# Long convolution by transforms: TensorE adds up the products of every second frequency class instead of VectorE

## The chip, the cores and the metric

One Trainium2 chip, one core. The metric is the device time of one execution in microseconds (us). TensorE does the matrix products (PE in the rows of the profile, PEld its weight loads), VectorE is DVE, ScalarE is ACT, GpSimd is POOL, and SyncE (SP) issues transfers.

## The reference, cut to what matters

The program is a decoder of two layers over `x` of shape (2, 1024, 256). Its first mixer is a Hyena operator: two long convolutions, one after the other, each followed by a product with a gate. This is the part that the change touches.

```python
n_fft = 2 * L                                   # L = 1024
for n in range(ORDER):                          # ORDER = 2
    v_fft = jnp.fft.rfft(v, n=n_fft, axis=-1)
    h_fft = jnp.fft.rfft(h[n], n=n_fft, axis=-1)
    y = jnp.fft.irfft(v_fft * h_fft, n=n_fft, axis=-1)[..., :L]
    v = y * x[:, n]
return v.transpose(0, 2, 1) @ w_out.T + b_out
```

After it come attention over a context, a slot mixer, an attention in chunks, a second attention over the context and a layer of experts. The change doesn't touch those.

## The kernel before, in words

The convolution runs in `hyena_convolve`, the second block of the program. The transform of length 2048 is split into eight classes of frequencies; a class has 128 frequencies, its own forward matrix `FW[:, c]` and its own inverse matrix `IV[:, c]`. Everything is float32 and 512 wide (batch times channels). The classes are worked on in four pairs, in the order `ORDER` with `classes(n)`; each pair has a first class (i = 0) and a second class (i = 1). There are three rounds of four pairs of forward transforms: the filters (before the part of interest), then the signal of the first convolution (`o = 0`), then that of the second (`o = 1`).

For pair number s of a convolution the work passes between the engines like this:

- `spread` (VectorE; lines 437 to 479) makes the inputs of the forward transforms of a pair in buffer `U`, two buffers in turn.
- `forward` (TensorE): `complex_product`, four matmuls for each class, lines 748 to 751, rows `PS<-X,FW`. Results of the first class are in PSUM banks 0 and 1, of the second in banks 2 and 3. It waits for the products of the pair before, class by class, because these read the same banks.
- `multiply` (VectorE): for each class three instructions form the four real products of the spectrum with the filter's spectrum `HS`. Line 842 makes the two with the filter's real part at once (128x1024), line 844 one product with its sign turned and line 846 the last one (128x512 each). All go to buffer `T[:, i]`, which has four slots for each class. Then line 850 "joins": slots 0 and 1 plus slots 2 and 3, 128x1024, once for each class. There is one `T` for each class, so the products of a class wait until the inverse transform of the same class of the pair before has been computed (`inverses`).
- `inverse` (TensorE): `complex_product` again, four matmuls for each class on the joined `T`, rows `PS<-cv_t,IV`, into banks 4 and 5 for the first class and 6 and 7 for the second. The first class waits for `joined` and for `held` of the pair before; the second for `joined` and `sums` of the pair before, since `sum_pair` reads banks 6 and 7.
- `hold` (ScalarE, line 803) copies the inverse of the first class out of PSUM; `sum_pair` (VectorE, line 859, two instructions) combines it with that of the second class; `combine` (lines 869 and 872) and `gather` (lines 880 and 887) build the time signal out of the pairs; `update` (line 894) multiplies by the gate.

Nothing reorders instructions: each engine runs its own list in program order. TensorE's list for one convolution is, with F for forward and I for inverse, a and b for the first and second class of a pair: F0a F0b F1a F1b I0a I0b F2a F2b I1a I1b F3a F3b I2a I2b I3a I3b. VectorE's list is written out at the end of the block: spread 0 and 1, multiply 0, spread 2, multiply 1, spread 3, sum_pair 0, multiply 2, sum_pair 1, combine, multiply 3, sum_pair 2, gather, sum_pair 3, combine, gather, update. The second convolution needs the updated signal of the first, and the output projection that of the second.

Of the kernel before, what the change touches and what calls it, by code (L numbers as in the profile page):

```python
# [22 lines left out]
ALU = mybir.AluOpType  # L23
# [221 lines left out]
def warm_up(t, m, bank, rhs, count=WARM_UPS):  # L245


    for _ in range(count):
        t.matmul(m.PS[:, bank, :], m.ident[:, :], rhs, start=True, stop=True)  # L249
# [455 lines left out]
def hyena_convolve(nc, d, m):  # L705
# [3 lines left out]
    U, OD, GS, T = cv.U, cv.OD, cv.GS, cv.T  # L709
# [12 lines left out]
    with ExitStack() as scope:  # L722
        sem = lambda n: new_semaphore(nc, m, f"cv_{n}")
        sb = lambda n, shape: scope.enter_context(nc.sbuf_tensor(f"cv_{n}", shape, F32))
        FW, IV = m.FW, m.IV
# [3 lines left out]
        kept, products, joined, inverses, held, sums, combined, started, added = (  # L729
            sem(n) for n in ("kept", "products", "joined", "inverses", "held", "sums", "combined", "started", "added"))  # L730
# [3 lines left out]
        with nc.Block(no_gpsimd_drain=True) as block:  # L734
            @block.sync
            def _(sp):
                load(sp, m.w_hyena_out)
                sp.wait_ge(spectra, 2 * PAIRS * (ORDERS + 1))
                x = d["x"].rearrange("(i p) d -> p i d", p=P)
                for g in range(GROUPS):  # L740
                    sp.dma_start(m.X[:, 4 * g:4 * g + 4, :], x[:, 4 * g:4 * g + 4, :]).then_inc(m.x_loaded[g], 16)

            @block.tensor
            def _(t):
                def complex_product(bank, M, c, re, im, sign):

                    plus, minus = (1, 2) if sign > 0 else (2, 1)
                    t.matmul(m.PS[:, bank, :], M[:, c, 0, :], re, start=True, stop=False)
                    t.matmul(m.PS[:, bank, :], M[:, c, minus, :], im, start=False, stop=True)
                    t.matmul(m.PS[:, bank + 1, :], M[:, c, 0, :], im, start=True, stop=False)  # L750
                    return t.matmul(m.PS[:, bank + 1, :], M[:, c, plus, :], re, start=False, stop=True)  # L751

                def forward(n):
                    for i, c in enumerate(classes(n)):
                        t.wait_ge(halves, 2 * n + 2)
                        if 0 < n <= PAIRS:
                            t.wait_ge(kept, 4 * n - 2 + 2 * i)
                        elif n > PAIRS:
                            t.wait_ge(products, 6 * (n - PAIRS) - 3 + 3 * i)
                        re, im = U(n)[:, 2 * i, :], U(n)[:, 3 - 2 * i, :]  # L760
                        complex_product(2 * i, FW, c, re, im, -1 if i else 1).then_inc(spectra, 1)

                def inverse(r):
                    for i, c in enumerate(classes(r)):
                        t.wait_ge(joined, 2 * r + i + 1)
                        if r >= 1 and i == 0:
                            t.wait_ge(held, 2 * r)
                        elif r >= 1:
                            t.wait_ge(sums, 2 * r)
                        complex_product(4 + 2 * i, IV, c, T[:, i, 0, :], T[:, i, 1, :], 1 if i else -1).then_inc(inverses, 1)  # L770

                t.wait_ge(m.transforms_loaded, 32)
                for n in range(PAIRS):
                    forward(n)
                for o in range(ORDERS):
                    if o:
                        t.wait_ge(products, 6 * PAIRS * o)
                        t.wait_ge(cv.mixed, 4 * (o + 1) + 4)
                        warm_up(t, m, 0, m.FW[:, 0:2, 0:2, :])
                    for s in range(PAIRS + 1):  # L780
                        if s < PAIRS:
                            forward(PAIRS * (o + 1) + s)
                        if s >= 1:
                            inverse(PAIRS * o + s - 1)
                t.wait_ge(products, 6 * PAIRS * ORDERS)
                t.wait_ge(added, PER_ORDER * ORDERS)
                warm_up(t, m, 0, m.FW[:, 0:2, 0:2, :])
# [41 lines left out]
            def _(v):  # L829
                def multiply(r):  # L830

                    o = r // PAIRS
                    if r == 0:
                        v.wait_ge(kept, 4 * PAIRS)
                    for i, c in enumerate(classes(r)):
                        v.wait_ge(spectra, 2 * (PAIRS + r) + i + 1)
                        if r >= 1:
                            v.wait_ge(inverses, 2 * r - 1 + i)
                        re, im = (HS[:, c, z, o * D:(o + 1) * D].unsqueeze(1) for z in range(2))
                        both = lambda x: x.rearrange("p r (b n) -> p (r b) n", b=B)  # L840
                        one = lambda x: x.rearrange("p (b n) -> p b n", b=B)
                        v.tensor_tensor(both(T[:, i, 0:2, :]), both(m.PS[:, 2 * i:2 * i + 2, :]),
                                        re.to_broadcast([P, 2 * B, D]), ALU.mult).then_inc(products, 1)
                        v.scalar_tensor_tensor(one(T[:, i, 2, :]), one(m.PS[:, 2 * i + 1, :]), -1.0, im.to_broadcast([P, B, D]),
                                               ALU.mult, ALU.mult).then_inc(products, 1)
                        v.tensor_tensor(one(T[:, i, 3, :]), one(m.PS[:, 2 * i, :]), im.to_broadcast([P, B, D]),
                                        ALU.mult).then_inc(products, 1)
                    for i in range(2):
                        v.wait_ge(products, 6 * r + 3 * i + 3)
                        v.tensor_tensor(T[:, i, 0:2, :], T[:, i, 0:2, :], T[:, i, 2:4, :], ALU.add).then_inc(joined, 1)  # L850

                def sum_pair(r):

# [49 lines left out]
                for o in range(ORDERS):  # L903
                    at = PAIRS * (o + 1)
                    mix_evens(v, m, cv, o + 1)
                    start_evens(v, m, cv, o + 1)
                    spread(at)
                    spread(at + 1)
                    r = PAIRS * o
                    multiply(r)  # L910
                    spread(at + 2)
                    multiply(r + 1)
                    spread(at + 3)
                    sum_pair(r)
                    multiply(r + 2)
                    sum_pair(r + 1)
                    combine(2 * o)
                    multiply(r + 3)
                    sum_pair(r + 2)
                    gather(2 * o)  # L920
                    sum_pair(r + 3)
                    combine(2 * o + 1)
                    gather(2 * o + 1)
                    update(o)
# [1568 lines left out]
```

## Time and profile before

| | |
|---|---|
| runs | 1011.22, 1019.96, 1017.65 us |
| median | 1017.65 us |
| profiled execution | 1009.31 us, its span 1007.3 us |
| mean granted TensorE clock over the span | 0.912 |
| busy over the span | PE 812.1 us (81%), DVE 667.5 us (66%), ACT 409.1 us (41%), POOL 286.0 us (28%) |

The span is the time from the first to the last instruction; the profiled execution took 2.0 us more than its span. It lies 8.3 us below the median of the other runs, which differ among themselves by 8.7 us. Shares over the whole span say little here, since the convolution is one of many stages; the rows further down are from that stage.

### The profile page before, as it was taken

How to read it: one execution, taken by the hardware profiler on the slowest of the kernel's cores; microseconds unless marked ns; L12 is line 12 of the kernel's file. 1: busy time of each engine (PE TensorE's matmuls, PEld its weight loads, DVE VectorE, ACT ScalarE, POOL GpSimd, SP SyncE). 2: the span in 40 equal slices, each digit the busy share in tenths (PEclk: the TensorE clock that was granted, in tenths of full speed). 3: DMA queues.
4: the chain of work that ended last, by engine and by line, in shares of the span. 5: the costliest groups of instructions: out<-in, count | busy, mean ns of one | idle time of the engine just before them, and what ended most of it. 6: DMA issues, size and time to landing. Idle time of an engine off the chain costs nothing. (4 is left out here: it accounts for less than half of the span.)

```text
span 1007.3 us, 13065 instructions
## 1 busy us (share of the span) xinstructions
PE 812.1 (81%) x3469; PEld 561.8 (56%) x3469; DVE 667.5 (66%) x1564; ACT 409.1 (41%) x962; POOL 286.0 (28%) x262
## 2 busy tenths in 40 slices
PE   7785979807982877865985878999989999999982
PEld 2343433303331764633543665688868888888851
DVE  4888499999998765847698585574325433335666
ACT  5463320210020545424002434256646666666653
POOL 0620000000001300210156201677727700027774
PEclk9797989857985998979997999999999999999996
DMA  7000000000020061000999093378758755668865
GB/s 275 1 0 6 10 0 1 0 0 0 1 84 16 17 183 47 1 0 1 326 408 366 29 401 127 114 225 258 252 164 271 236 161 165 161 186 267 264 176 157
DMA packets 88958, 134.88 MB, mean 134 GB/s; under 512 B 14104, under 2 KB 72280, under 8 KB 87610
## 3 DMA queue, kind: packets, MB, share of 16 engines
q1 hardware_dynamic: 51938, 83.66, 25.4%
q0 software_dynamic: 9216, 25.18, 8.0%
q10 hardware_dynamic: 27736, 25.22, 7.3%
q8 instruction: 33, 0.54, 0.3%
q14 instruction: 35, 0.29, 0.1%
HBM read 68.87 MB, written 65.14 MB: 133 GB/s over the span
## 5 line engine op out<-in xcount | busy, mean ns | idle before, releaser
L2066 PE MATMUL PS<-EW,ex_xgT 128*128 x756 | 195.8, 382 | 0.7 <-ACT ex_xgT L2132 0.4
L2303 DVE TENSOR_TENSOR IV<-IV,PS 128x128 f32<-128x128 f32 x189 | 54.6, 289 | 145.4 <-ACT IV L2138 141.3
L2066 PEld LDWEIGHTS PS<-EW,ex_xgT 128*128 128x128 f32 x756 | 129.5, 191 | 11.3 <-issue 1.3
L1928 POOL DMA_INDIRECT sorted<-X,ex_row x96 | 98.2, 1023 | 80.0 <-DVE ex_row L2226 51.3
L2079 PE MATMUL PS<-EW,IV 128*128 x378 | 113.1, 381 | 0.2 <-DVE IV L2309 0.2
L2132 ACT ACTIVATE ex_xgT<-PS 128x256 f32<-128x256 f32 x189 | 72.5, 384 | 90.7 <-ACT zeros L2144 84.3
L1936 POOL DMA_INDIRECT IV<-outputs,ex_row x64 | 62.5, 976 | 111.4 <-DMA outputs<-zeros 91.7
L2144 ACT ACTIVATE zeros<-PS 128x256 f32<-128x256 f32 x189 | 72.6, 384 | 29.5 <-PE PS L2079 28.8
L947 POOL TENSOR_TENSOR X<-X,ho_bias 128x512 f32<-128x512 f32 x8 | 9.8, 1267 | 257.4 <-POOLq L734 257.4
L2079 PEld LDWEIGHTS PS<-EW,IV 128*128 128x128 f32 x378 | 71.9, 191 | 10.8 <-issue 1.1
L2051 PE MATMUL PS<-ident,ex_xg 128*128 128x128 f32 x378 | 72.4, 274 | 4.9 <-DMA ex_xg<-sorted 4.3
L2309 DVE COPY IV<-PS 128x128 f32<-128x128 f32 x189 | 54.8, 290 | 24.9 <-PE PS L2073 24.2
L2051 PEld LDWEIGHTS PS<-ident,ex_xg 128*128 128x128 f32 x378 | 53.2, 141 | 24.3 <-DMA ex_xg<-sorted 4.7
L2138 ACT ACTIVATE IV<-PS 128x128 f32<-128x128 f32 x189 | 52.4, 277 | 5.6 <-PE PS L2066 5.6
L2073 PE MATMUL PS<-ident,IV 128*128 128x128 f32 x189 | 51.7, 273 | 0.0
L803 ACT ACTIVATE cv_z<-PS 128x512 f32<-128x512 f32 x16 | 8.7, 594 | 100.6 <-PE PS L751 71.0
L331 PE MATMUL PS<-ident,X 128*128 128x128 f32 x160 | 23.8, 279 | 27.5 <-DVE X L309 15.9
L249 PE MATMUL PS<-FW,ident 128*128 128x512 f32 x12 | 11.3, 1094 | 42.8 <-DVE cv_sums L450 24.2
L561 PE MATMUL PS<-XT,pj_w 128*128 128x512 f32 x96 | 45.8, 633 | 0.0
L661 DVE SCALAR_TENSOR_TENSOR pj_taps<-pj_padded,cols,pj_taps 128x2048 f32<-128x2048 f32 x12 | 40.6, 3386 | 6.8 <-ACT pj_taps L641 6.6
L285 DVE TENSOR_TENSOR X<-PS,X 128x512 f32<-128x512 f32 x40 | 27.2, 681 | 22.6 <-PE PS L1749 8.3
L1936 POOL DMA_INDIRECT FW<-outputs,ex_row x32 | 31.3, 978 | 25.8 <-DMA outputs<-zeros 16.3
(385 smaller groups left out, 1619.3 us busy)
## 6 DMA issues: line engine op xcount, KB each, us to landing
ex_xg<-sorted SPq DMA_DIRECT2D x189, 128.0 KB
outputs<-zeros ACTq DMA_DIRECT2D x189, 128.0 KB
sorted<-zeros SPq DMA_DIRECT2D x2, 6656.0 KB, 40.4
EW<-in_experts SPq DMA_DIRECT2D x8, 1536.0 KB, 21.1
sorted<-zeros SPq DMA_DIRECT2D x1, 11776.0 KB, 48.3
XT<-in_xT SPq DMA_DIRECT2D x4, 512.0 KB, 8.6
X<-in_x SPq DMA_DIRECT2D x4, 512.0 KB, 5.4
out<-X SPq DMA_DIRECT2D x4, 512.0 KB, 3.4
```

What stands on the lines that cost most here:

```text
L561: ins = t.matmul(m.PS[:, n % 4, :], W[:, k, c * P:(c + 1) * P], m.XT[:, k, g * BANK:(g + 1) * BANK], start=k == 0, stop=k == KD - 1)
L1928: pool.indirect_dma_start(m.sorted[b][:, :], bass.IndirectOffsetOnAxis(ap=row[:, i, k:k + 1], axis=0), m.X[:, i, :], None).then_inc(spread ...
L1936: pool.indirect_dma_start(yg(n), None, m.outputs[b][:, :], bass.IndirectOffsetOnAxis(ap=row[:, i, k:k + 1], axis=0)).then_inc(fetched[n % ...
L2051: ins = t.transpose(m.PS[:, XB + j % 2, k * P:(k + 1) * P], XG[:, j % RING, k * P:(k + 1) * P], m.ident[:, :])
L2066: ins = t.matmul(m.PS[:, GB + j % 2, 0:D], XGT[:, j % 2, k, :], weights_of(j, k * D), start=k == 0, stop=k == KD - 1)
L2073: t.transpose(m.PS[:, TB + j % 2, 0:P], HG[:, j % 2, :], m.ident[:, :]).then_inc(h_turned, 1)
L2079: t.matmul(m.PS[:, DB + j % 2, 0:D], HGT[:, j % 2, :], weights_of(j, 2 * D), start=True, stop=True).then_inc(downed, 1)
L2132: a.activation(XGT[:, j % 2, :, :], m.PS[:, j % 2, 0:KD * P].rearrange("p (k t) -> p k t", k=KD), ACT.Copy).then_inc(x_ready, 1)
L2138: a.activation(SG[:, j % 2, :], m.PS[:, 2 + j % 2, 0:P], ACT.Silu).then_inc(silued, 1)
L2144: a.activation(Y[:, j % STORES, :], m.PS[:, 6 + j % 2, 0:D], ACT.Copy).then_inc(y_ready, 1)
L2303: v.tensor_tensor(HG[:, j % 2, :], SG[:, j % 2, :], m.PS[:, 2 + j % 2, P:2 * P], ALU.mult).then_inc(h_ready, 1)
L2309: v.tensor_copy(HGT[:, j % 2, :], m.PS[:, 4 + j % 2, 0:P]).then_inc(hT_ready, 1)
```

## The change

The sum of the products is a linear step ahead of a linear transform, so it can be done in the accumulation of the matmuls: the inverse of (slot 0 + slot 2) is the inverse of slot 0 plus the inverse of slot 2. The change does that for the second class of each pair: eight matmuls on the four unjoined slots instead of four on the two joined ones. The first class is still joined by VectorE, and its join now stands right behind its own three products, ahead of the products of the second class. The inverse of the second class waits for `products` instead of `joined`.

```diff
                 def inverse(r):
                     for i, c in enumerate(classes(r)):
-                        t.wait_ge(joined, 2 * r + i + 1)
+                        if i == 0:
+                            t.wait_ge(joined, r + 1)
+                        else:
+                            t.wait_ge(products, 6 * r + 6)
                         if r >= 1 and i == 0:
                             t.wait_ge(held, 2 * r)
                         elif r >= 1:
                             t.wait_ge(sums, 2 * r)
-                        complex_product(4 + 2 * i, IV, c, T[:, i, 0, :], T[:, i, 1, :], 1 if i else -1).then_inc(inverses, 1)
+                        if i == 0:
+                            complex_product(4, IV, c, T[:, 0, 0, :], T[:, 0, 1, :], -1).then_inc(inverses, 1)
+                            continue
+                        rr, ir, ii, ri = (T[:, 1, n, :] for n in range(4))
+                        for n, (plane, x) in enumerate(((0, rr), (0, ii), (2, ri), (2, ir))):
+                            t.matmul(m.PS[:, 6, :], IV[:, c, plane, :], x, start=n == 0, stop=n == 3)
+                        for n, (plane, x) in enumerate(((0, ri), (0, ir), (1, rr), (1, ii))):
+                            ins = t.matmul(m.PS[:, 7, :], IV[:, c, plane, :], x, start=n == 0, stop=n == 3)
+                        ins.then_inc(inverses, 1)
...
-                    for i in range(2):
-                        v.wait_ge(products, 6 * r + 3 * i + 3)
-                        v.tensor_tensor(T[:, i, 0:2, :], T[:, i, 0:2, :], T[:, i, 2:4, :], ALU.add).then_inc(joined, 1)
+                        if i == 0:
+                            v.wait_ge(products, 6 * r + 3)
+                            v.tensor_tensor(T[:, 0, 0:2, :], T[:, 0, 0:2, :], T[:, 0, 2:4, :], ALU.add).then_inc(joined, 1)
```

TensorE's list at the inverse of a pair (the second pair of the first convolution), before. Line 748 starts a `complex_product`; the names on the right are the tile written and those read.

```order
L748 MATMUL PS<-cv_t,IV 128x512 [waits cv_held,cv_joined]
L749 MATMUL PS<-cv_t,IV 128x512
L750 MATMUL PS<-cv_t,IV 128x512
L751 MATMUL PS<-cv_t,IV 128x512
L748 MATMUL PS<-cv_t,IV 128x512 [waits cv_sums,cv_joined]
L749 MATMUL PS<-cv_t,IV 128x512
L750 MATMUL PS<-cv_t,IV 128x512
L751 MATMUL PS<-cv_t,IV 128x512
```

The same place in the changed kernel, where lines 778 and 780 are the new matmuls.

```order
L748 MATMUL PS<-cv_t,IV 128x512 [waits cv_held,cv_joined]
L749 MATMUL PS<-cv_t,IV 128x512
L750 MATMUL PS<-cv_t,IV 128x512
L751 MATMUL PS<-cv_t,IV 128x512
L778 MATMUL PS<-cv_t,IV 128x512 [waits cv_sums,cv_products]
L778 MATMUL PS<-cv_t,IV 128x512 x3
L780 MATMUL PS<-cv_t,IV 128x512 x4
```

The second class has eight matmuls where it had four; the places around it in the list are unchanged. VectorE's list at `multiply` (the first pair of the first convolution), before:

```order
L842 TENSOR_TENSOR cv_t<-PS,cv_hs 128x1024 [waits cv_spectra,cv_kept]
L844 SCALAR_TENSOR_TENSOR cv_t<-PS,cv_hs 128x512
L846 TENSOR_TENSOR cv_t<-PS,cv_hs 128x512
L842 TENSOR_TENSOR cv_t<-PS,cv_hs 128x1024 [waits cv_spectra]
L844 SCALAR_TENSOR_TENSOR cv_t<-PS,cv_hs 128x512
L846 TENSOR_TENSOR cv_t<-PS,cv_hs 128x512
L850 TENSOR_TENSOR cv_t<-cv_t 128x1024 [waits cv_products] x2
L437 TENSOR_TENSOR X<-cv_sums 128x1024 [waits cv_spectra,cv_mixed]
```

And VectorE's list at the same place in the changed kernel, where lines 853, 855, 857 and 861 are the former 842, 844, 846 and 850:

```order
L853 TENSOR_TENSOR cv_t<-PS,cv_hs 128x1024 [waits cv_spectra,cv_kept]
L855 SCALAR_TENSOR_TENSOR cv_t<-PS,cv_hs 128x512
L857 TENSOR_TENSOR cv_t<-PS,cv_hs 128x512
L861 TENSOR_TENSOR cv_t<-cv_t 128x1024 [waits cv_products]
L853 TENSOR_TENSOR cv_t<-PS,cv_hs 128x1024 [waits cv_spectra]
L855 SCALAR_TENSOR_TENSOR cv_t<-PS,cv_hs 128x512
L857 TENSOR_TENSOR cv_t<-PS,cv_hs 128x512
L437 TENSOR_TENSOR X<-cv_sums 128x1024 [waits cv_spectra,cv_mixed]
```

One join of two is gone, and the other has moved up behind the products of the first class.

## Rows read from the trace of the kernel before

**Rows 1.** Busy time by stretch: engines with counts, granted clock (PEclk), DMA

```profile
142.00:194.00 52.00, 45.95 (x106) 19.60 (x105) 48.25 (x56) 7.53 (x14) 0.00 (x0) 0.98 0.00 0
194.00:200.00 6.00, 5.99 (x8) 2.57 (x9) 6.00 (x8) 0.00 (x0) 0.00 (x0) 0.58 0.00 1
```

**Rows 2.** Waits by releaser in 90 to 330 us: total, times, longest

```profile
PE PS L748 <- DVE cv_t L850: 8.1, 2, 4.1
PE PS L748 <- DVE cv_q L859: 2.4, 2, 1.2
PE PS L748 <- DVE cv_t L846: 1.7, 2, 0.8
```

**Rows 3.** TensorE in order of time, first convolution: start, duration, line, [idle before]

```profile
142.68 1.02 PE L748 MATMUL PS<-X,FW 128*128 128x512 f32 x2
...
156.41 1.02 PE L748 MATMUL PS<-cv_t,IV 128*128 128x512 f32 x2
...
158.98 1.02 PE L751 MATMUL PS<-cv_t,IV 128*128 128x512 f32 x2
160.85 1.10 PE L748 MATMUL PS<-X,FW 128*128 128x512 f32 x2 [0.85 <-DVE cv_t L846]
161.79 1.02 PE L749 MATMUL PS<-X,FW 128*128 128x512 f32 x2
...
170.37 1.02 PE L751 MATMUL PS<-cv_t,IV 128*128 128x512 f32 x2
172.57 1.10 PE L748 MATMUL PS<-cv_t,IV 128*128 128x512 f32 x2 [1.18 <-DVE cv_q L859]
...
188.95 1.02 PE L751 MATMUL PS<-cv_t,IV 128*128 128x512 f32 x2
194.01 2.08 PE L748 MATMUL PS<-cv_t,IV 128*128 128x512 f32 x2 [4.04 <-DVE cv_t L850]
...
200.06 1.02 PE L748 MATMUL PS<-cv_t,IV 128*128 128x512 f32 x2
...
202.64 1.02 PE L751 MATMUL PS<-cv_t,IV 128*128 128x512 f32 x2
```

**Rows 4.** VectorE in order of time, first convolution

```profile
144.68 0.68 DVE L846 TENSOR_TENSOR cv_t<-PS,cv_hs 128x512 f32<-128x512 f32 x1
146.31 1.23 DVE L842 TENSOR_TENSOR cv_t<-PS,cv_hs 128x1024 f32<-128x1024 f32 x1 [0.94 <-PE PS L751]
148.65 2.35 DVE L850 TENSOR_TENSOR cv_t<-cv_t 128x1024 f32<-128x1024 f32 x2
150.91 1.22 DVE L437 TENSOR_TENSOR X<-cv_sums 128x1024 f32<-128x1024 f32 x1
...
158.29 1.22 DVE L842 TENSOR_TENSOR cv_t<-PS,cv_hs 128x1024 f32<-128x1024 f32 x1
...
165.22 1.22 DVE L437 TENSOR_TENSOR X<-cv_sums 128x1024 f32<-128x1024 f32 x1
...
170.08 2.34 DVE L859 TENSOR_TENSOR cv_q<-cv_z,PS 128x1024 f32<-128x1024 f32 x2
172.34 1.22 DVE L842 TENSOR_TENSOR cv_t<-PS,cv_hs 128x1024 f32<-128x1024 f32 x1
...
203.75 2.35 DVE L859 TENSOR_TENSOR cv_q<-cv_z,PS 128x1024 f32<-128x1024 f32 x2 [2.18 <-issue]
```

**Rows 5.** TensorE in order of time at 352, and three warm-up matmuls (line 249) that share one stationary operand

```profile
352.57 0.63 PE L331 MATMUL PS<-ident,X 128*128 128x128 f32 x4 [1.52 <-DVE X L309]
...
428.51 2.74 PE L249 MATMUL PS<-AT,ident 128*128 128x512 f32 x6
```

**Rows 6.** TensorE in order of time, end of the second convolution

```profile
288.06 1.02 PE L751 MATMUL PS<-cv_t,IV 128*128 128x512 f32 x2
293.15 2.07 PE L748 MATMUL PS<-cv_t,IV 128*128 128x512 f32 x2 [4.07 <-DVE cv_t L850]
...
299.12 1.02 PE L748 MATMUL PS<-cv_t,IV 128*128 128x512 f32 x2
```

## The prediction, made before the change was run

> **What bounds the kernel now.** I read the busy time by stretch first, to see which engine the convolution leans on. It seems to lean on both: from 142 to 194 us VectorE is busy 48.25 of 52 us and TensorE 45.95 [rows 1]. Shares that close don't say which of two engines ends the stage, so the next view is the waits. TensorE waits for VectorE three times in each convolution: 0.85 us ahead of F2a for products, 1.18 us ahead of I1b for the sums, and 4.04 us ahead of I3a for the joins [rows 2, 3]. The reader should add what follows the long wait: behind it the granted clock is 0.58 against 0.98 before (2.4 GHz is full, 1.2 GHz half) [rows 1], and the four matmuls of I3a take from 194.01 to 200.06, 6.05 us [rows 3]. The stage ends with sum_pair 3 on VectorE, which waits for I3b: last matmul at 202.64, plus 1.02, and line 859 starts at 203.75 [rows 3, 4]. From there to the next convolution only VectorE and ScalarE work on a fixed list. So the time of a convolution moves by just what the start of sum_pair 3 moves by, and that start is TensorE's list plus its gaps.
>
> **The price of a matmul.** A 128x512 matmul call shows as a row of two records. From 142.68 to 158.98 are 19 steps without a gap: 16.30 / 19 = 0.858 us a call [rows 3]. Four take 3.43, eight 6.86. After a gap the first one takes 0.08 more (160.85 to 161.79) [rows 3]. The added matmuls have the same shape, so no bound from elsewhere is needed.
>
> **What is added.** Four matmuls for each pair, four pairs: 16 x 0.858 = 13.73 us for each convolution, all on TensorE.
>
> **What is removed.** One join for each pair on VectorE. Two joins take 148.65 to 150.91, so one is 1.13 us [rows 4]. The join that stays must now wait for the product issued right before it; from the end of line 846 at 145.36 it starts, I take it, 0.06 later, where back-to-back instructions overlap by 0.08, so it gives back some 0.14. Net about 1.0 us for each pair, 8 us of VectorE time in all. None of it counts by itself: it counts only where TensorE waits for VectorE.
>
> **The sum, as a walk through the first convolution.** I keep each engine's list and durations from the rows and put in the waits. Up to I0a TensorE is not changed: F0, F1 and I0a run without a gap and I0b starts at 156.41 [rows 3]; the join and the products of pair 0 are done well before they are needed.
> - VectorE: the join starts at 145.42 and ends its slot at 146.56, where the products of the second class start (146.31 before). They end their slot 2.34 later at 148.90, 2.0 earlier than the 150.91 of before. spread 2 takes 158.29 - 150.91 = 7.38 [rows 4], to 156.28.
> - Now a wait stands in the way that wasn't there: the products of multiply 1 overwrite `T`, so their first class waits for I0a (one step before 156.41, complete 1.02 later, 156.57) and their second for I0b, which takes 6.86 from 156.41 and is complete at 163.43. The second class starts at 163.54 (160.62 before). The gain of 2 us is gone, and queued behind it are spread 3 and sum_pair 0.
> - TensorE: F2 starts at 163.27 straight behind I0b, with no gap, since the first-class products are long done. F2 to 170.14, I1a to 173.57. VectorE ends multiply 1 at 165.88, spread 3 (170.08 - 165.22 = 4.86) at 170.74, sum_pair 0 (2.26; 2.34 with its end) at 173.08; with 0.15 from its end to the matmul (172.42 to 172.57) I1b could start at 173.23 [rows 3, 4]. TensorE comes to it at 173.57: no gap, by a margin of 0.34.
> - I1b to 180.43, F3 to 187.29, I2a to 190.73, I2b to 197.59. VectorE has multiply 2 done at 183.0 and sum_pair 1 at 185.3: no gap. I3a runs from 197.59 to 201.02, warm, where before it started at 194.01 and cold.
> - I3b waits for sum_pair 2, which stands behind the second-class products of multiply 3, which wait for I2b: 197.75 + 0.11 + 2.33 + 2.34 + 0.15 = 202.68. A gap of 1.66 us, the one new wait.
> - I3b takes 6.94, its last result is there at 209.78 and sum_pair 3 starts at 209.88, against 203.75: **6.1 us later**.
>
> The same as a balance: added 13.73; removed gaps (start less the previous start less 0.858, with the slow restart) of 1.01 + 0.08, 1.34 + 0.08 and 4.20, and the slow matmuls of I3a, 6.05 - 3.43 = 2.62, together 9.33; the new gap 1.66 + 0.08. That is 13.73 - 9.33 + 1.74 = 6.14. In the second convolution the short gaps are the same [rows 2], the long one is 293.15 - 288.92 = 4.23 and I3a takes 5.97 [rows 6], so 13.73 - 9.28 + 1.74 = 6.19. **In all +12.3 us.** From 0.91 to 1.00 of TensorE's time in the stage would be work: it is the engine that the stage is bound by, and work was moved onto it. Behind the convolution all is paced by its result (X is reloaded behind F3 of the second convolution, some 40 us before it is needed), so I let nothing swallow the shift.
>
> The profiled execution of before, 1009.31 us (span 1007.3), would become 1021.6. It lies 8.3 below the median, so against the median of the runs the forecast is 1017.65 + 12.3 = **1030.0 us**, 1.2% slower.
>
> **A rule weighed against the rows.** Three warm-up matmuls that share a stationary operand take 2.74 us for six records [rows 5]. A record is 1.02 - 0.43 = 0.59 long, so (2.74 - 0.59) / 5 = 0.43 us from one to the next, half of 0.858: the same as where the operand changes. The Trainium skill, in TensorE: Matmul & The Clock Gate, Step-by-step, says that weights are loaded apart so that one load may serve many matmuls. In the new code each stationary plane is used twice in a row, so by that rule one might hope for cheaper seconds; this trace doesn't agree. The same page, Back-to-back issue gap, has 131 ns a matmul of 512 columns in a sustained stream and 216 ns by its formula for a single one; with the four passes of true FP32 (FP8 and Floating Point Precision) an estimate is 0.52 or 0.86 us a call. The sum would be 16 x 0.52 = 8.4 by the one and 13.8 by the other; the trace has the second.
>
> **Rivals.**
> - *VectorE is the bound after all.* It is 93% busy in the stage and TensorE waits for it, not the other way, in the long gaps. If each pair gave back its 1.0 us, the time would be 1017.65 - 8.2 = 1009.5. Against: 13.73 us of matmuls must fit into 9.3 us of gaps, which they can't. Chance 0.03.
> - *The second matmul on one stationary plane is cheap.* This is the case that is not slower: of the eight matmuls of a second class four follow one with the same plane, 16 in a convolution. If each came 0.43 us sooner, 6.9 us would go, and the change is 6.15 - 6.9 = -0.7 for each convolution, 1016.2 us. It decides from a saving of 0.38 us apiece on. Against: the warm-up rows above. Chance 0.04.
> - *The new gap cools TensorE.* If the clock fell to half during the 1.66 us ahead of I3b, four of its matmuls would take some 2.6 more, as I3a does now: +5.2, 1035.2 us. Against: 1.18 us leave the pace as it is [rows 3], and after 1.52 us four 128x128 matmuls take 0.63 us, at full pace [rows 5]; for: 4.04 us do cool it. Chance 0.08.
> - *Part of the shift is swallowed downstream*, by a transfer that paces a later stage whatever the convolution does. I find none, but I haven't followed all 1007 us. Up to half: 1024. Chance 0.07.
>
> **How the numbers follow.** The forecast has 0.78. Small margins (0.34 us ahead of I1b, waits for the join) give it +10 to +15, and two medians of three runs that scatter over 8.7 us move it by 3 or so. The range 1021 to 1037 takes in the swallowed and the cooled case and leaves out the two others and the tails. A change below about 1% (10 us) can't be told from none here. The forecast, at 12.3, lies only just beyond, so about a fifth of its chance counts as within 1%: slower 0.78 x 0.8 + 0.08 + 0.02 = 0.73, faster 0.03, the rest 0.24 within.
>
> **What the profile after would show.** If right: eight rows of the second class without gaps at 0.86; multiply's second class waiting some 3.3 us three times in each convolution for the inverse; no slow I3a and no half clock there; one TensorE gap of some 1.5 us ahead of I3b; sum_pair 3 of the first convolution near 209.9 and 6.1 us later relative to F0a in both. If wrong: matmuls of the second class at another pace than 0.86, the long gap ahead of I3a still there, half clock in I3b, or a stage behind the convolution that is shorter than before.

## The result and the profile after

| | before | after |
|---|---|---|
| median, all runs of the first comparison | 1014.43 us (1007.47 to 1019.96, 4 runs) | 1029.92 us (1029.80 to 1032.28, 4 runs) |
| the same kernels, later, in more rounds | 1008.95 us (11 runs) | 1024.30 us (1022.80 to 1033.99, 6 runs) |
| profiled execution, its span | 1009.31, 1007.3 us | 1029.97, 1028.0 us |

The change makes the kernel slower: the ratio is 1.0182, interval (95%) 1.0128 to 1.0235, and in the later comparison 1.0163, interval 1.0130 to 1.0197. The forecast was 1.2%.

The busy time by stretch after, from TensorE's second step in the stage to the place where the long wait was before. Columns: length, PE, PEld, DVE, ACT, POOL busy with counts, granted clock, DMA share, GB/s.

```profile
142.00:194.00 52.00, 52.00 (x122) 22.99 (x121) 42.43 (x49) 5.01 (x11) 0.00 (x0) 1.00 0.00 0
```

Against [rows 1] TensorE has gone from 45.95 to 52.00 busy of 52.00 us, at full clock, and VectorE from 48.25 to 42.43. The waits in the stage, after:

```profile
DVE cv_t L853 <- PE PS L780: 19.1, 6, 3.2
PE PS L778 <- DVE cv_q L870: 3.0, 2, 1.5
```

All three waits of [rows 2] are gone. TensorE has one in each convolution, 1.5 us ahead of I3b for the sums (line 870 is the former 859), and VectorE has three a convolution for the eight-matmul inverse, 3.2 us each, as written down. TensorE in order of time after, which answers to [rows 3] (line 778 and 780 are the two groups of four):

```profile
156.71 3.60 PE L778 MATMUL PS<-cv_t,IV 128*128 128x512 f32 x8
160.14 3.60 PE L780 MATMUL PS<-cv_t,IV 128*128 128x512 f32 x8
163.57 1.02 PE L748 MATMUL PS<-X,FW 128*128 128x512 f32 x2
...
197.91 1.02 PE L748 MATMUL PS<-cv_t,IV 128*128 128x512 f32 x2
...
200.48 1.02 PE L751 MATMUL PS<-cv_t,IV 128*128 128x512 f32 x2
203.00 3.67 PE L778 MATMUL PS<-cv_t,IV 128*128 128x512 f32 x8 [1.50 <-DVE cv_q L870]
206.51 3.60 PE L780 MATMUL PS<-cv_t,IV 128*128 128x512 f32 x8
```

Eight calls take 163.57 - 156.71 = 6.86 us, so 0.858 each; F2 follows with no gap; I3a runs from 197.91, warm. VectorE after, which answers to [rows 4]:

```profile
146.84 1.22 DVE L853 TENSOR_TENSOR cv_t<-PS,cv_hs 128x1024 f32<-128x1024 f32 x1
...
149.17 1.22 DVE L437 TENSOR_TENSOR X<-cv_sums 128x1024 f32<-128x1024 f32 x1
...
163.84 1.23 DVE L853 TENSOR_TENSOR cv_t<-PS,cv_hs 128x1024 f32<-128x1024 f32 x1 [3.19 <-PE PS L780]
...
171.03 2.34 DVE L870 TENSOR_TENSOR cv_q<-cv_z,PS 128x1024 f32<-128x1024 f32 x2
...
210.56 2.35 DVE L870 TENSOR_TENSOR cv_q<-cv_z,PS 128x1024 f32<-128x1024 f32 x2 [3.49 <-issue]
```

Nearly everything stands 0.31 us later than in the walk, since F0a starts at 137.57 instead of 137.26. Spread 2 starts at 149.17 (149.17 - 0.31 = 148.86, the walk had 148.90), the second-class products of pair 1 at 163.84 (walk 163.54 + 0.31), sum_pair 3 at 210.56 (walk 209.88 + 0.31 = 210.19). The stretch from the start of F0a to that of sum_pair 3 was 66.49 and 66.33 us in the two convolutions and is 72.99 and 72.67: **+12.84 us**, for 12.3 forecast.

But the span grew by 20.7. The rest is behind the convolution. The next two rows are, before and after, the stretch from the first matmul of the output projection to the first expert matmul (line 2051):

```profile
326.50:655.40 328.90, 257.21 (x1189) 178.50 (x1188) 224.67 (x723) 115.84 (x230) 81.68 (x70) 0.92 0.41 156
```

```profile
339.20:679.50 340.30, 268.53 (x1189) 186.65 (x1190) 224.69 (x723) 115.74 (x230) 83.38 (x72) 0.89 0.40 151
```

The same 1189 matmul records need 268.5 instead of 257.2 us, VectorE's and ScalarE's work is the same to 0.1, and the granted clock is 0.89 instead of 0.92. TensorE's 11.3 us more are all but the whole of the 11.4 us by which the stretch is longer. The experts behind it take 348.5 instead of 351.9. The balance is 0.3 + 12.8 - 0.5 (convolution to projection) + 11.4 - 3.4 = 20.6. Behind the convolution that is 7.5 us more. I had not foreseen this part, and half of the experiments are on it.

### The profile page after: what moved, and what is told of

The parts are those of the page before. It is cut to its first block and busy times, and to the rows that moved or that the text cites. A ratio compares the mean times of both kernels' runs of the same rounds, so it can differ in the third digit from the quotient of the medians.

```text
span 1028.0 us, 13185 instructions
## 1 busy us (share of the span) xinstructions
PE 842.8 (82%) x3533; PEld 578.9 (56%) x3533; DVE 660.0 (64%) x1556; ACT 408.9 (40%) x962; POOL 285.2 (28%) x262
## 5 line engine op out<-in xcount | busy, mean ns | idle before, releaser
L331 PE MATMUL PS<-ident,X 128*128 128x128 f32 x160 | 26.2, 298 | 27.4 <-DVE X L309 16.4
L331 PEld LDWEIGHTS PS<-ident,X 128*128 128x128 f32 x160 | 19.4, 153 | 36.7 <-DVE X L309 35.5
```

## The experiments

In each table row "stretch" is F0a to sum_pair 3, first and second convolution; "middle" is the output projection to the first expert matmul; all from one profiled execution.

| kernel | stretch, us | middle, us | span, us |
|---|---|---|---|
| before | 66.49, 66.33 | 328.9 | 1007.3 |
| e4_before_again | 66.56, 66.36 | 328.8 | 1008.1 |
| after | 72.99, 72.67 | 340.3 | 1028.0 |
| e5_after_again | 72.98, 72.68 | 338.3 | 1028.2 |
| e1_reorder | 62.91, 62.81 | 329.4 | 1000.4 |
| e2_late_join | 77.82, 78.51 | 340.0 | 1039.0 |
| e3_double_inverse | 79.43, 79.99 | 329.4 | 1034.1 |
| e6_alternate | 72.71, 72.54 | 334.7 | 1023.5 |
| e8_last_pair | 64.62, 65.35 | 336.1 | 1011.8 |
| e12_pool_join | 64.75, 63.61 | 330.1 | 1002.7 |
| e7_delay | 66.46, 66.34 | 343.6 | 1032.6 |
| e9_delay_twice | 66.56, 66.35 | 331.0 | 1036.3 |
| e10_after_delay | 73.00, 72.68 | 330.7 | 1036.0 |
| e11_delay_small | 65.35, 66.69 | 338.1 | 1016.4 |

A stretch begins with calls at half pace, and what these lose differs by up to 0.9 us. In e8_last_pair the first calls of F0a lose 2.5 us by it in the second convolution and 1.7 in the first, which is the difference between its two stretches. So a few tenths between two kernels mean nothing here.

**e1_reorder: the order without the matmuls.**

```diff
-                    for i in range(2):
-                        v.wait_ge(products, 6 * r + 3 * i + 3)
-                        v.tensor_tensor(T[:, i, 0:2, :], ...).then_inc(joined, 1)
+                        v.wait_ge(products, 6 * r + 3 * i + 3)
+                        v.tensor_tensor(T[:, i, 0:2, :], ...).then_inc(joined, 1)
```

(The two lines move into the loop over the classes.)

> The change of order alone: both joins stay on VectorE, each right behind its own three products; TensorE has its 64 matmuls for each convolution as before. Measured by the stretch from the start of F0a to the start of sum_pair 3, which is 66.49 and 66.33 us in the kernel before, 72.99 and 72.67 in the changed one. Theory (TensorE's list plus its gaps decides): I3a no longer waits for the whole of multiply 3, its gap falls from 4.2 to about 1.0 us and stays at full clock, I3b gets a gap of about 2.3, and the stretch is 3.6 us shorter, 62.8; -7.3 us in all, ratio 0.993. Rival (VectorE's total work decides): its list is as long as before, so no difference, 66.4.

Measured: 1002.29 us against 1009.37, ratio 0.9927, interval 0.9913 to 0.9941; stretch 62.91 and 62.81. TensorE of this kernel at the last pair:

```profile
187.87 1.02 PE L751 MATMUL PS<-cv_t,IV 128*128 128x512 f32 x2
189.72 1.13 PE L748 MATMUL PS<-cv_t,IV 128*128 128x512 f32 x2 [0.83 <-DVE cv_t L849]
...
192.40 1.02 PE L751 MATMUL PS<-cv_t,IV 128*128 128x512 f32 x2
195.66 1.10 PE L748 MATMUL PS<-cv_t,IV 128*128 128x512 f32 x2 [2.24 <-DVE cv_q L858]
```

The 4.04 us ahead of I3a have become 0.83, at full clock (190.68 - 189.72 = 0.96 for the first call), and there is the gap ahead of I3b. VectorE has the same instructions; only what TensorE waits for changed place. The rival is out. This kernel is faster than both.

**e2_late_join: the matmuls without the order.** The join of the first class goes back behind the products of both classes (it moves out of the loop again).

> The changed kernel with the join of the first class back behind the products of both classes: TensorE's eight matmuls without the new order. Theory: the last gap ahead of I3a comes back with 3.9 us and with it the half clock, and the stretch from F0a to sum_pair 3 is 11.6 us longer than before, 78.0; about +23 us in all. Rival (the eight matmuls are all of the cost): as the changed kernel, 72.8.

Measured 1040.93 us; stretch 77.82 and 78.51. TensorE at I3a, first convolution:

```profile
203.25 1.93 PE L748 MATMUL PS<-cv_t,IV 128*128 128x512 f32 x2 [3.71 <-DVE cv_t L860]
204.98 1.91 PE L749 MATMUL PS<-cv_t,IV 128*128 128x512 f32 x2
206.68 1.11 PE L750 MATMUL PS<-cv_t,IV 128*128 128x512 f32 x2
```

The long gap is back and the first two calls behind it are at half pace (1.7 us each), as expected. So the order, which the change brings along as if by the way, is worth 5.3 us a convolution in it (78.2 to 72.8), and the sum of the change is two parts of opposite sign: -3.5 us for the order alone, +10.0 for the matmuls on top of it. The total of e2_late_join was expected at about +23 us and is +31.6 (1009.37 to 1040.93, one run); the middle stretch has 11 us of it.

**e3_double_inverse: TensorE's part by itself.**

```diff
+                        if i:
+                            complex_product(6, IV, c, T[:, 1, 0, :], T[:, 1, 1, :], 1)
                         complex_product(4 + 2 * i, IV, c, T[:, i, 0, :], T[:, i, 1, :], 1 if i else -1).then_inc(inverses, 1)
```

> The added TensorE work by itself: the kernel before, with both joins and its order, but the inverse of each second class is computed twice into the same banks (the second overwrites the first), so 16 more matmuls of 128x512 for each convolution on other operands and with no plane used twice in a row. Theory: 16 x 0.858 = 13.7 us are added and only the gap ahead of F2a (1.0) is filled, the one ahead of I3a stays at 3.9 with half clock: stretch +12.8 us, 79.2. If the matmuls of the changed kernel are cheaper than others, these would add visibly more a call than 0.86.

Measured 1036.09 us; stretch 79.43 and 79.99, +12.9 and +13.7 (12.8 expected). The second is 0.8 above the walk. I1b waits 1.76 us in both, where before it is 1.18.

**e6_alternate: no plane twice in a row.**

```diff
-((0, rr), (0, ii), (2, ri), (2, ir))    and    ((0, ri), (0, ir), (1, rr), (1, ii))
+((0, rr), (2, ri), (0, ii), (2, ir))    and    ((0, ri), (1, rr), (0, ir), (1, ii))
```

> The changed kernel with the eight matmuls of each second class in another order, so that no two neighbours use the same stationary plane. Theory (a second use in a row is no cheaper): the same stretch from F0a to sum_pair 3 to 0.3 us, 72.8. Rival (a second use in a row saves something): the stretch is longer by 16 times the saving.

Measured 1025.45 us; stretch 72.71 and 72.54, 0.28 and 0.13 shorter than after, all of it at the half-pace calls that F0a starts with. Two calls of four, this order:

```profile
155.18 3.60 PE L778 MATMUL PS<-cv_t,IV 128*128 128x512 f32 x8
158.61 3.60 PE L780 MATMUL PS<-cv_t,IV 128*128 128x512 f32 x8
```

3.43 us from one to the other, as in the changed kernel. A plane used twice in a row saves nothing, and the rival falls. What it doesn't test is one load for several matmuls, of which the Trainium skill tells (TensorE: Matmul & The Clock Gate, Step-by-step): in the changed kernel too every matmul record has a weight load of its own, 64 loads for the 64 records of line 778 and 64 for the 64 of line 780. The loads run beside the matmuls (22.99 us of loads in a stretch in which TensorE is busy for all of 52.00), and what a spared load would give no run here shows.

**e8_last_pair: TensorE's joins only where its longest gap was.** On top of e1_reorder, the second class of the last pair alone is summed by eight matmuls.

> The order of the change (each join right behind its products) on all pairs, and TensorE adds up the products of the second class only in the last pair of each convolution, where it has the longest gap; VectorE joins all others. Theory (list plus gaps): the gap ahead of I3b falls from 2.3 to 1.1 us, four more matmuls cost 3.4, net of the freed time the stretch is 1.8 us shorter than before and 1.9 longer than with the order alone: 64.7. Rival (a gap on TensorE makes its matmuls free): 62.8 or less.

Measured 1013.76 us (one run); stretch 64.62 and 65.35, 1.7 and 2.5 longer than with the order alone. Even there it doesn't pay: the wait for sum_pair 2 shrinks from 2.24 to 0.98 us, as expected, and four more matmuls of 0.858 go behind it.

**e12_pool_join: the join on the idle engine.**

```diff
+            @block.gpsimd
+            def _(pool):
+                for r in range(PAIRS * ORDERS):
+                    pool.wait_ge(products, 6 * r + 6)
+                    pool.tensor_tensor(T[:, 1, 0:2, :], T[:, 1, 0:2, :], T[:, 1, 2:4, :], ALU.add).then_inc(pool_joined, 1)
```

> The join of every second class is moved to GpSimd, which has nothing to do in this stage; the first class is joined by VectorE right behind its products; TensorE has its 64 matmuls for each convolution. The same join leaves VectorE as in the change, but no matmul is added. Theory (list plus gaps, a join on GpSimd taken at 2.0 to 3.2 us from its 1.27 us for half the width): stretch from F0a to sum_pair 3 of 59.3 to 59.9 us, 6.8 less than before and 3.3 less than with the order alone; ratio 0.987. Rival (GpSimd and VectorE get in each other's way): VectorE's operations beside the join take visibly longer, and the stretch is 62.8 or more.

Measured 1005.69 us against 1009.35, ratio 0.9969, interval 0.9954 to 0.9983; stretch 64.75 and 63.61. Better than before and worse than e1_reorder; the walk missed by 5 and 4 us. The rival names a cause that the trace shows. GpSimd's join, and VectorE's line 473 beside it:

```profile
163.74 3.26 POOL L794 TENSOR_TENSOR cv_t<-cv_t 128x1024 f32<-128x1024 f32 x1 [12.18 <-DVE cv_t L853]
```

```profile
163.58 1.21 DVE L437 TENSOR_TENSOR X<-cv_sums 128x1024 f32<-128x1024 f32 x1
164.71 3.44 DVE L473 TENSOR_TENSOR cv_odd<-cv_sums 128x512 f32<-128x512 f32 x2
168.18 1.22 DVE L477 TENSOR_TENSOR X<-X,cv_odd 128x1024 f32<-128x1024 f32 x1
```

The two additions of line 473 take 3.44 us; in the changed kernel they take 1.29:

```profile
167.31 1.29 DVE L473 TENSOR_TENSOR cv_odd<-cv_sums 128x512 f32<-128x512 f32 x2
```

Line 459 has the same: 1040 ns a piece here, 689 before. VectorE's additions from SBUF stand still for about 2.1 us while GpSimd works on the join, which is more than the 1.13 us that were taken off it. It happens at two joins of the four in each convolution. The additions that read PSUM (line 866) keep their 1211 ns. The two halts are 4.3 us a convolution, about the size of the miss; how much of them reaches the end of the stage I haven't worked out.

The first stretch is 1.1 us longer than the second, though its F0a loses 0.8 us less at the start. The reason is the clock at I1b, which waits 2.16 us in both. First convolution, then second:

```profile
173.07 1.10 PE L749 MATMUL PS<-cv_t,IV 128*128 128x512 f32 x2 [2.16 <-DVE cv_q L866]
174.00 1.68 PE L750 MATMUL PS<-cv_t,IV 128*128 128x512 f32 x2
175.47 1.92 PE L751 MATMUL PS<-cv_t,IV 128*128 128x512 f32 x2
```

```profile
271.22 1.10 PE L749 MATMUL PS<-cv_t,IV 128*128 128x512 f32 x2 [2.16 <-DVE cv_q L866]
272.15 1.02 PE L750 MATMUL PS<-cv_t,IV 128*128 128x512 f32 x2
273.01 1.02 PE L751 MATMUL PS<-cv_t,IV 128*128 128x512 f32 x2
```

One time the clock falls to half behind it (1.71 us from 175.47 to the next call, 1.7 us lost in all), the other time it doesn't.

**e4_before_again and e5_after_again: is the rest behind the convolution chance?**

> The kernel before once more, unchanged, for a second trace. The ratio measured (1.018) is larger than the 12.8 us that the two convolutions grew by, and the trace after is 20.7 us longer in span. Theory: the runs of before scatter by 12 us in stages behind the convolution, so this trace shows the convolution at 66.4 us twice, and the stages behind it longer or shorter by some us. Rival: the change lengthens later stages: then this trace has them as short as the first one of before.

> The changed kernel once more, in more rounds beside the kernel before. Theory: the convolutions again at 72.8 us each, +12.8 in all. In the stages behind the convolution the first trace after took 7.4 us more than before, with a lower granted clock in several stretches. If that belongs to this kernel, it is there again and the ratio is 1.020; if it was chance of one execution, the ratio is 1.013.

The trace of before agrees with the first one: 328.8 for the middle, so it isn't that which is unusual. The second of after has 338.3, and again TensorE's busy time has grown by as much as the stretch (266.8 against 257.2 us). But the six runs of the changed kernel fall in two places, four at 1022.8 to 1025.3 and two at 1030.2 and 1034.0; the profiled one is of the second kind, and so are all four of the first comparison. The mean granted clock of a run tells the same: 0.918 to 0.921 in the four, 0.910 to 0.915 in the others. The four are 13.9 to 16.4 us above the median of before, 1 to 4 more than the 12.8 of the convolutions; the two are 21 and 25 above. So neither answer: a loss of 8 to 12 us or of 1 to 4, from one execution to the next. I can't compare stages for the faster kind, since no trace of this very kernel is of it. The nearest is e6_alternate, which differs only in the order of the planes: 1025.45 us, clock 0.918, middle 334.7.

The kernel before has such runs too. Of more than forty, three took 1017.65, 1018.84 and 1019.96 us and all others at most 1011.22; two of the three are in the median of 1017.65 that the forecast starts from.

**e7_delay, e9_delay_twice, e11_delay_small: the kernel before, later.**

```diff
                     update(o)
+                for n in range(10):         # 20 in e9_delay_twice, 2 in e11_delay_small
+                    v.tensor_tensor(Q[:, 1, 0:2, :], Q[:, 0, 0:2, :], Q[:, 0, 2:4, :], ALU.add).then_inc(idled, 1)
+                    v.wait_ge(idled, n + 1)
```

> The kernel before with ten additions of 128x1024 on VectorE behind the last gate product, each waiting for the one ahead, 10 x 1.26 = 12.6 us of plain delay, and no other change: TensorE's work and the data are as before. It sets the stages behind the convolution as late as the changed kernel does. If the 7.4 us more of those stages come from where they start in time, this kernel takes 12.6 + about 7, ratio 1.019. If they come from something else in the changed kernel, it takes 12.6, ratio 1.0125.

> The kernel before with twice the plain delay behind the last gate product, twenty additions, 25.2 us. The delay of 12.6 us cost 24 to 25 us, since the stages behind it ran at a lower granted clock; the kernel with the doubled inverse started them 24.7 us late and lost nothing there (329.4 us from the output projection to the first expert matmul, as before). Theory (what these stages lose hangs on the moment at which they start, not on how late they are): started 25.2 us late they take about 329 to 331 again, and the whole costs 25 to 27 us, ratio 1.026. Rival (each delay costs about twice itself, as idle time of TensorE): 50 us, ratio 1.05.

> The kernel before with a plain delay of two additions, 2.5 us. Theory (the moment counts): a shift this small may already cost more than itself; the kernel with the last pair on TensorE started these stages 4.5 us early and they took 7 us more. Stages from the output projection to the first expert matmul between 329 and 344 us; if they stay at 329, the delay costs 2.5.

12.6 us of delay cost 25.4 (1034.39 against 1008.95, ratio 1.0250, interval 1.0230 to 1.0271), more than the 12.6 + 7 expected. 25.2 us cost 28.3 (1037.23 against 1008.98, ratio 1.0281, interval 1.0259 to 1.0303). The kernel with 2.5 us of delay took 1018.38 us in its one run. That can't be called the price of the delay, since the kernel before had a run of 1018.84 in the same comparison. The loss isn't the changed kernel's own: a delay with none of its instructions brings one about, at 14.8 us in the middle stretch (granted clock 0.89 there), and at twice the delay it is nearly gone, 2.2 (0.92). That the changed kernel's loss is the same is likely and not shown. The place where it arises can be seen at one matmul group, line 191 of the same code. First the kernel before (e4_before_again), then e7_delay:

```profile
353.43 0.63 PE L331 MATMUL PS<-ident,X 128*128 128x128 f32 x4 [1.51 <-DVE X L309]
354.38 1.16 PE L191 MATMUL PS<-x_kT,x_wq 128*128 128x128 f32 x8 [0.32 <-ACT x_kT L179]
355.38 0.61 PE L194 MATMUL PS<-x_kT,x_bq_wide 128*128 128x128 f32 x4
```

```profile
365.92 0.63 PE L331 MATMUL PS<-ident,X 128*128 128x128 f32 x4 [1.52 <-DVE X L309]
366.87 1.89 PE L191 MATMUL PS<-x_kT,x_wq 128*128 128x128 f32 x8 [0.32 <-ACT x_kT L179]
368.55 1.06 PE L194 MATMUL PS<-x_kT,x_bq_wide 128*128 128x128 f32 x4
```

The waits ahead are the same to 0.01 us, 1.51 and 0.32; in one the clock stays at 2.4 GHz, in the other it has fallen to 1.2. The matmuls of the 16 us ahead are the same too: from 336.74 to 353.43 in the one and from 349.21 to 365.92 in the other, each starts 12.47 to 12.49 us later. And e11_delay_small shows that the fall isn't tied to the instruction either. Its list is that of before up to the delay, which comes a hundred us later, but I3a of the first convolution reads:

```profile
192.52 1.13 PE L749 MATMUL PS<-cv_t,IV 128*128 128x512 f32 x2 [4.04 <-DVE cv_t L851]
193.48 1.52 PE L750 MATMUL PS<-cv_t,IV 128*128 128x512 f32 x2
194.80 1.91 PE L751 MATMUL PS<-cv_t,IV 128*128 128x512 f32 x2
196.50 1.41 PE L752 MATMUL PS<-cv_t,IV 128*128 128x512 f32 x2
```

Behind the same 4.04 us as in [rows 3] the first call is at full pace and the half pace begins in the second. So the place where the clock falls differs between executions in which TensorE has done the same just before; what sets it, these traces don't show.

**e10_after_delay: the changed kernel, later.**

> The changed kernel with the plain delay of 12.6 us behind it, so that its later stages start near 351.5 us instead of 339. Theory (the moment counts): they take some 8 us less than in the changed kernel (330 to 332 instead of 338 to 340), and the delay of 12.6 us costs only 3 to 6 us in all, about 1030 us. Rival (the changed kernel's loss behind the convolution is its own): 12.6 us more, 1037 us or above.

Measured 1038.30 us (1038.00 to 1042.64), middle 330.7 at a granted clock of 0.92, as expected, against 338.3 and 340.3 at 0.89. So the changed kernel too can have a middle stretch as short as before. The total is not as expected: the span is 7.8 us above the 1028.2 of e5_after_again, not 3 to 6 (the middle starts 14.0 later, is 7.6 shorter, and the experts behind it take 1.4 more), and the median 1038.3 is what the rival said; set against the faster kind of the changed kernel (1023) the delay costs 15. That the moment of the start alone decides is refuted: e11_delay_small starts its middle stretch at 327.1 and takes 338.1, e4_before_again at 327.4 and takes 328.8.

## Why the prediction was right, and where it was not

1. *TensorE's list plus its gaps ends the stage.* Right; e1, e2, e3 and e8 were foretold from it at -3.6, +11.6, +12.8 and -1.8 a convolution and gave -3.5, +11.8, +13.3 and -1.4 (mean of both). Only e12 missed, by 4 to 5 us, where VectorE's own durations changed. TensorE's share of work in the stage, put at 1.00, is 0.98, since it still waits 1.50 of 72.99 us.
2. *An added matmul costs 0.858 us.* Right, for either order of planes (e6).
3. *The removed join counts only where TensorE waits.* Right, and stronger than put: VectorE went from 48 to 42 of 52 us busy, and the kernel is slower. VectorE as the bound, the faster rival, falls.
4. *The walk.* Of its steps the start of spread 2, the wait of the products for I0b, no gap ahead of F2a and I1b, a warm I3a and 1.5 us ahead of I3b are in the trace within 0.1 us. The stretch was foretold at +6.1 and +6.2, it is +6.50 and +6.34. 0.35 of the first arises between the end of the last matmul row (210.11) and the start of sum_pair 3: 0.45 us, where before there is 0.1. It is there again in e5_after_again, e6_alternate and e2_late_join; I don't know what it waits for.
5. *The new gap cools TensorE.* It doesn't here: full pace follows the 1.50 us in all eight cases of after, e5, e6 and e10, and the 2.24 us in both of e1_reorder. But 2.16 us in e12 cooled it one time of two. And my evidence against it, the 0.63 us behind 1.52 us of waiting [rows 5], proves less than I took it for, since e7_delay has the same wait and the clock falls just behind.
6. *"Behind the convolution all is paced by its result, so I let nothing swallow the shift."* This step failed. I looked for what could swallow the shift, not for what could add to it: the stages behind took 7.5 us more in the first trace and 8.3 in the second (e5 against e4), while TensorE's granted clock in the middle stretch went from 0.92 to 0.89. The mechanism that I held against I3b was at work in another part of the program.
7. *The number.* 1029.92 was measured and 1030.0 forecast, which is better than the working deserves. I added 12.3 to a median of 1017.65, which four runs put at 1014.43 and later ones at 1009; the 3 to 9 us that the forecast lacked behind the convolution made up for that. That is luck. By ratio the forecast of 1.012 lies just below both intervals (1.0128 and 1.0130 at their low ends).

What stays open: what sets where the clock falls, and so why the runs of the changed kernel, and of the kernel before, fall in two places. It was told apart from the changed kernel's instructions (e7) and from the bare starting time (e11), no further.

## What to carry to other kernels

Before work is moved from one busy engine to another, set the added time on the second against the gaps that it has, not against the load of the first: 13.7 us of matmuls didn't fit into 9.3 us of gaps, and four matmuls, 3.43 us, were a poor price for a 1.13 us addition that overlapped with others. A change often holds two edits; tried apart, the order of the joins alone gave 0.7% and the rest of the change took that away three times over. A shift in time isn't neutral for what comes behind it (12.6 us cost 25.4 here): judge such a change by several runs, and by the stage's own stretch.

## What the runs showed of the hardware

- A plain delay of 12.6 us on VectorE cost 25.4 us, one of 25.2 us cost 28.3, and TensorE's granted clock in the middle stretch was 0.89 in the first (e7_delay) and 0.92 in the second (e9_delay_twice), as in e4_before_again (0.92).
- Behind equal waits of 1.51 and 0.32 us (e4, e7) the clock was full in one execution and half in the other; after 4.04 us (before, e11) it fell one call later; after 2.16 us (e12) it fell in one convolution and not in the other.
- A GpSimd addition of 128x1024, all of it in SBUF, took 2.36 us where VectorE worked from PSUM beside it, and 3.26 where VectorE worked from SBUF; VectorE's two additions of 128x512 took 3.44 us instead of 1.29.
